# A graph-network layer with a fallback: where each engine's ending stands in its instruction stream

### What is the reference?

```python
h = maximum(layernorm(x), 0)                            # 500 x 256
layer_input = relu(bn(h))
msg = relu(bn(layer_input[src] @ w1 + b1))              # 16500 x 64
kern = relu(edge_attr @ kw1 + kb1) @ kw2 + kb2          # 16500 x (65*64)
kern = kern.reshape(-1, 65, 64)
msg = einsum('ejk,ek->ej', kern[:, 1:, :], msg) + kern[:, 0, :]
update = segment_sum(msg * edge_weight[:, None], dst, num_segments=500)
update = relu(bn(update))                               # 500 x 64
out = x + bn(update @ w2 + b2)                          # 500 x 256
```

### Which lines change?

Before, the comparison asks for a flag above zero, the body of the condition holds the fallback sweeps, and the ending follows behind both paths. After, the comparison asks for a flag below one; its body holds the engine's ending, and an else part holds the fallback sweeps and a second copy of the ending. An engine with a zero flag thus comes to its ending without leaving the line of its instructions, and passes over the else part behind its ending. The instructions of the ending and their waits are the same. GpSimd has no ending.

```diff
-        def sweeps(eng, sweep, after=None):
-            sweep(0)
+        def load_flag(eng):
             eng.wait_ge(flag_ready, 1)
-            missed = eng.value_load(flag[0:1, 0:1], min_val=0, max_val=P)
-            with eng.If(missed > 0):
+            return eng.value_load(flag[0:1, 0:1], min_val=0, max_val=P)
+
+        def finish(eng, missed, sweep, ending=None, redo=None):
+            with eng.If(missed < 1):
+                if ending:
+                    ending()
+            with eng.Else():
                 with eng.Fori(1, SWEEPS + 1) as s:
                     eng.wait_ge(sweep_done, s)
                     sweep(s)
                 eng.wait_ge(sweep_done, SWEEPS + 1)
-                if after:
-                    after()
+                if redo:
+                    redo()
+                if ending:
+                    ending()
             eng.end_ifs()
...
@@ gpsimd
-            sweeps(pool, sweep)
+            sweep(0)
+            missed = load_flag(pool)
+            finish(pool, missed, sweep)
@@ scalar: the loops that were behind sweeps(act, sweep) are now ending()
+            sweep(0)
+            missed = load_flag(act)
+            def ending():
...
+            finish(act, missed, sweep, ending)
@@ vector: the same with the additions to outs
+            with dve.If(missed < 1):
+                ending()
+            with dve.Else():
...
+                ending()
             dve.end_ifs()
@@ tensor
-            sweeps(pe, sweep, after=redo_first_half)
-            pe.wait_ge(first_half_made, 1)
-            pe.sem_inc(u_done, 1)
...
+            def ending():
+                pe.wait_ge(first_half_made, 1)
+                pe.sem_inc(u_done, 1)
+                sum_halves(0)
+                pe.wait_ge(sweep_done, 1)
+                update(1, range(OUT_AFTER))
+                out_rows(0)
+                update(1, range(OUT_AFTER, UPD_STEPS)).then_inc(u_done, 1)
+                sum_halves(1)
+                out_rows(1)
+            sweep(0)
+            missed = load_flag(pe)
+            finish(pe, missed, sweep, ending, redo_first_half)
```

More of the change, by code:

```diff
@@ L461, in _ @@
             act.wait_ge(index_ready, 1)
[L462 to L474, removed]
+            sweep(0)
+            missed = load_flag(act)
+            def ending():
+                for c in range(2):
+                    act.wait_ge(u_done, c + 1)
+                    nc.scalar.copy(usum[:, c], pr[:, :, c * P:c * P + NP]).then_inc(halves_copied, 1)
+                    act.wait_ge(halves_summed, c + 1)
+                    nc.scalar.activation(updt[:, c * NP:(c + 1) * NP], pf[:, c, 0:NP], ACT.Relu,
+                                         scale=scl[:, UPD:UPD + 1], bias=bia[:, UPD:UPD + 1]).then_inc(updt_ready, 1)
+                for c in range(2):
+                    act.wait_ge(out_ready, 2 * c + 2)
+                    act.dma_start(out_rows_of[rest, c], outs[rest, c]).then_inc(out_sent, 16)
+            finish(act, missed, sweep, ending)
         @block.vector
@@ L687, in _ @@
             dve.sem_inc(sweep_done, 1)
-            dve.wait_ge(flag_ready, 1)
-            missed = dve.value_load(flag[0:1, 0:1], min_val=0, max_val=P)
-            with dve.If(missed > 0):
+            missed = load_flag(dve)
+            def ending():
+                dve.wait_ge(xb_ready, 1)
+                for c in range(NC):
+                    dve.wait_ge(out_mm, c + 1)
+                    nc.vector.tensor_tensor(outs[:, c // 2, c % 2, :], xs[:, c // 2, c % 2, :],
+                                            pa[0:NP, c, 0:D], ALU.add).then_inc(out_ready, 1)
+            with dve.If(missed < 1):
+                ending()
+            with dve.Else():
                 dve.wait_ge(first_half_made, 1)
```

### Where does the old version spend its time?

The page is one execution under the profiler, slowest core; times in us unless marked ns, Lnnn a source line. Parts: engine busy times, 40 slices in busy tenths (PEclk is TensorE's granted clock), DMA queues, the critical chain, the costliest instruction groups (busy, mean ns, idle before and its releaser), DMA issues.

```text
span 134.4 us, 4645 instructions
## 1 busy us (share of the span) xinstructions
PE 107.8 (80%) x1577; PEld 88.8 (66%) x1577; DVE 93.6 (70%) x332; ACT 58.5 (44%) x200; POOL 73.2 (54%) x74
## 2 busy tenths in 40 slices
PE   0017996769959999989999989789999999647960
PEld 0013131458849889769979979688989999536730
DVE  6578649908874688799699699699699688600201
ACT  6946129466370438436539453523533453020020
POOL 8500000788787788777788777777877773000000
PEclk9999999999995999999999999999999999975797
DMA  4979995735982169888221741121212121000022
GB/s 135 279 260 294 395 369 177 254 116 106 276 349 56 46 177 354 148 232 349 56 59 46 154 107 51 46 62 40 62 40 63 39 71 39 7 7 7 0 81 76
DMA packets 6428, 18.43 MB, mean 137 GB/s; under 512 B 1540, under 2 KB 2052, under 8 KB 5890
## 3 DMA queue, kind: packets, MB, share of 16 engines
q1 hardware_dynamic: 3088, 10.91, 22.6%
q0 software_dynamic: 2656, 6.36, 19.8%
q10 hardware_dynamic: 658, 0.82, 2.0%
HBM read 19.16 MB, written 1.02 MB: 150 GB/s over the span
## 4 chain that ended last, share of the span: by engine, by line
PE 37%; POOL 18%; issue 14%; DVE 11%; DMA 10%; DVEq 4%; ACT 2%; PEld 1%; PEldq 0%; ACTq 0%; POOLq 0%
POOL sg L331 17%; PE pa L867 11%; PE pr L820 7%; PE pf L839 7%; DMA sg<-m_table,gidx 5%; DVE am L636 4%; DMA xs<-in_x 3%; PE pa L756 3%; DMA m_table<-mtab 3%; PE pa L870 2%; DVE oh L597 2%; PE pr L726 2%; DVE rhs L612 2%; PE pf L750 2%; DVEq L619 1%
## 5 line engine op out<-in xcount | busy, mean ns | idle before, releaser
L331 POOL DMA_INDIRECT sg<-m_table,gidx x65 | 66.6, 1025 | 38.3 <-DMA m_table<-mtab 18.8
L409 ACT ACTIVATE sm<-pf,par 128x64 f32<-128x64 f32 x128 | 29.7, 314 | 44.1 <-PE pf L839 35.6
L636 DVE TENSOR_TENSOR am<-am,pa 128x140 f32 x129 | 37.9, 293 | 14.7 <-PE pa L870 9.7
L839 PE MATMUL pf<-m,oh 125*128 125x64 bf16 x768 | 28.1, 194 | 0.5 <-DVE oh L597 0.5
L839 PEld LDWEIGHTS pf<-m,oh 125*128 125x128 bf16 x768 | 26.8, 101 | 1.9 <-issue 1.9
L612 DVE TENSOR_TENSOR rhs<-rq,wa 128x264 f32<-128x264 f32 (+1 forms) x65 | 27.4, 424 | 0.6 <-ACT rq L400 0.3
L597 DVE TENSOR_TENSOR oh<-srcb,nid 125x512 bf16<-125x512 f16 (+1 forms) x60 | 25.9, 434 | 0.2 <-issue 0.2
L867 PE MATMUL pa<-rhs,sg 128*128 128x132 f32 x130 | 23.1, 301 | 3.5 <-DMA sg<-m_table,gidx 2.4
L867 PE MATMUL pa<-rhs,sm 128*128 128x132 f32 x128 | 22.8, 302 | 1.1 <-DVE am L636 1.1
L867 PEld LDWEIGHTS pa<-rhs,sg 128*128 128x128 f32 x130 | 17.5, 193 | 7.8 <-issue 4.6
L870 PEld LDWEIGHTS pa<-wsel,rq 128*128 128x128 f32 x130 | 20.2, 195 | 0.0
(11 more groups left out here) (101 smaller groups left out, 70.0 us busy)
## 6 DMA issues: line engine op xcount, KB each, us to landing
ea<-in_ea_t SPq DMA_DIRECT2D x8, 512.0 KB, 13.5
ea<-in_ea_t SPq DMA_DIRECT2D x4, 1024.0 KB, 5.1
srcb<-in_src_row POOLq DMA_DIRECT2D x4, 512.0 KB, 9.4
sg<-m_table,gidx POOLq DMA_INDIRECT x65
kbd<-in_kmat SPq DMA_DIRECT2D x2, 384.0 KB
xs<-in_x SPq DMA_DIRECT2D x1, 448.0 KB
m_table<-mtab ACTq DMA_DIRECT2D x1, 448.0 KB
out_x<-h SPq DMA_DIRECT2D x2, 224.0 KB
```

What stands on the lines that cost most here:

```text
L331: pool.indirect_dma_start(out=sg[:, slot, t, :], out_offset=None, in_=table, in_offset=bass.IndirectOffsetOnAxis(ap=gidx[:, t0 + t:t0 + t ...
L409: ins = nc.scalar.activation(sm[:, pq, t, b, :], pf[:, pq, t * H:(t + 1) * H], ACT.Copy, scale=par[:, ds(tile + t, 1), b])
L636: nc.vector.tensor_tensor(win, win, got.rearrange("p (c a) -> p c a", a=HALVES), ALU.add).then_inc(added, 1)
L839: ins = nc.tensor.matmul(pf[:, pq, t * H:(t + 1) * H], oh[:, slot, c, t * P:(t + 1) * P], m3[:, c, part, :], start=c == 0 and part == 0, s ...
```

### How long did it take before?

| quantity | before |
| --- | --- |
| time, median of 3 runs | 137.28 us (136.91 to 137.70) |
| the profiled execution | 136.19 us, span 134.4 us |
| PE (TensorE matmul) busy | 107.8 us, 80% of the span |
| DVE (VectorE) busy | 93.6 us, 70% |
| POOL (GpSimd) busy | 73.2 us, 54% |
| ACT (ScalarE) busy | 58.5 us, 44% |
| PE, busy tenths in the last 8 of 40 slices | 9 9 6 4 7 9 6 0 |
| granted TensorE clock, tenths, in the same slices | 9 9 9 5 7 9 7 (last 7) |

### What happened to the run time?

| quantity | before | after |
| --- | --- | --- |
| time, median of 4 runs | 137.49 us (136.91 to 141.43) | 131.87 us (129.24 to 134.08) |
| the profiled execution | 136.19 us, span 134.4 us | 130.91 us, span 129.1 us |
| PE busy | 107.8 us | 104.7 us |
| PE, busy tenths in the last 8 slices | 9 9 6 4 7 9 6 0 | 9 9 9 9 5 9 5 0 |
| granted clock, the same slices, tenths | 9 9 9 7 5 7 9 7 | 9 9 9 9 9 9 9 7 |

In the page of the kernel before, the clock in the fifth slice from the end is 7 tenths, as here; the table ahead of the prediction has a 9 there.

The account below looks back on a forecast made before the run. It took the kernel as bound by a chain over engines from TensorE's last matmul of the sweep. 2.1 + 2.0 + 0.4 + 0.4 - 0.5 = 4.4 us gave 132.9 us, with caution 133.2 us, range 131.7 to 135.7 us.

Parts of the forecast that it names:

- 0.3 us of caution: Added to the forecast time, 132.9 to 133.2 us, since the clock may yet fall for part of the stretch.
- the 0.5 us charged for the branch behind the ending: ScalarE's branch over the else part, after its last store near 132.07 us: 2.7 us again, ending 0.5 us behind the old end.
- the 2.4 us for the first 48 matmuls of the update: Two gains in the update's first 48 matmuls: 2.0 us from the clock, 0.4 us from half the 0.81 us gap.
- not all of the standstill of 2.74 us would come back: Between sweep and update: VectorE's last addition ends at 117.92 us, so the update starts near 118.1, not 120.21 us, gaining 2.1 us.
- the standstill also costs clock: Behind TensorE's pause the clock is 0.50, a matmul 64 ns against 30 ns at 0.99; with short pauses it should hold.
- the low clock cost the first 48 matmuls of the update 2.0 us: From 120.21 us on, gap left out, the 48 matmuls would take some 1.8 us instead of 3.8 us, gaining 2.0 us.
- half of the 0.81 us gap among them would come back: Second TensorE gap, in the ending: half of its 0.81 us counted as gain, 0.4 us in the sum.
- the first output rows would gain 0.4 us: In the output rows behind the update's first 48 matmuls, the held clock was to gain some 0.4 us.
- The rival: At TensorE's comparison: falling through costs as much as branching; gap and low clock stay, 137.9 us; no chance of its own.

### Why was the prediction right in its mechanism and too small in its size?

The main cause of the gain is that TensorE no longer branches over the long code of the fallback between the sweep and the ending. With the new layout on TensorE alone, and the three other engines as before, the stretch from TensorE's last matmul of the sweep to the end took 12.57 us, against 12.66 us with the whole change and 18.03 us before. With the old layout and the branch kept, but only one instruction in the body that it skips, the standstill of 2.74 us was gone too. So it is not the taken branch as such, nor the comparison, but the length of what the branch skips. The Trainium skill, "Runtime: NRT & Kernel Launch", in its section "Instruction fetch mechanics", says that instructions are fetched ahead only in sequence, and that a taken branch to a target outside what is held waits for a fetch. The two runs agree with that, by 2.74 us over the fallback and no gap over one instruction. No view of the trace ties a fetch to the standstill, and how far a branch may reach was not tried.

The prediction said 133.2 us, from 131.7 to 135.7, out of a sum of 4.4 us less 0.3 us of caution, 4.1 us in all. The profiled executions differ by 5.3 us, which gives 131.9 us, just inside the range; the ratio of the times stands for 7.2 us (5.1 to 9.4) and gives 130.1 us, below it. The mechanism was right. What failed is the size of two terms of the sum: the 0.5 us charged for the branch behind the ending, which cost nothing, and the 2.4 us for the first 48 matmuls of the update, which gave 2.73 us; the 0.3 us taken off for a clock that might fall was not lost in the profiled execution either. Step by step:

- That not all of the standstill of 2.74 us would come back, since the second half of the update waits for VectorE's last addition: right. The update started 2.1 us earlier, as said, directly behind VectorE's signal. One thing that it had not seen: the ending's first signal went out before the last matmul of the sweep had ended, so the copy and the first sum were done with over a microsecond to spare.
- That the standstill also costs clock, and that the clock would hold without it: right in the profiled execution, at 1.00 where it had been 0.50. Of the other executions of the changed kernel there is no trace; their mean granted clock over the whole span was 0.993 in one and 0.967 and 0.968 in two, against 0.995 in the profiled one, and where it fell is not shown. With a standstill of 2.7 us put back into the changed kernel, without any branch, the clock was 0.50 again and the stretch to the end rose by 4.56 us: 2.13 us by the later start and 2.39 us by slower matmuls. With TensorE kept busy through a shorter delay of 1.9 us, the clock stayed at 1.00 and only the 1.1 us of later start were lost.
- That the low clock cost the first 48 matmuls of the update 2.0 us, and that half of the 0.81 us gap among them would come back, 2.4 us together: too small, they gave back 2.73 us. The split was off as well. At the low clock but with no branch, the 48 took 3.12 us, not 3.8 us; the clock is worth 1.24 us of them, and the branch's aftermath 1.49 us, the gap and more. With a taken branch over one instruction and the clock at 0.56 they took 3.08 us, so the aftermath too goes with the long branch. A branch over the fallback thus slowed TensorE twice, in front of the first instruction and again some matmuls later.
- That the branch behind the ending would put 0.5 us on the end, on ScalarE: wrong, and the largest miss. (From the issue of its last store at 132.07 us, 2.7 us end 0.4 us behind the old end of 134.4 us, so the term was also rounded up.) ScalarE, for which 2.7 us were assumed after TensorE's example, was through 0.4 us behind its last store (126.8 to 127.2 us). TensorE and VectorE did pay, until 128.6 and 128.5 us, but began earlier; the last store landed at 128.7 us, and from its issue to the end it took 2.35 us, against 2.33 us before. The price was hidden. With TensorE alone changed, TensorE was through only 0.1 us behind the landing of the last store, and the end came no later for it.
- That the first output rows would gain 0.4 us: they gave 0.52 us.

The measured parts make 2.10 + 2.73 + 0.52 + 0.02 = 5.37 us (the last is the rest of the update and the end together); against the sum of 4.4 us, 0.5 us are the branch at the end that cost nothing, 0.33 us the update, 0.12 us the output rows. The caution of 0.3 us, for a clock that might yet fall, had a reason: with the branch over one instruction, a pause of TensorE of 1.24 us, no longer than in the changed kernel (1.28 us), was followed by a clock of 0.56 in the profiled execution, at a cost of 1.56 us. The rival, that a comparison holds TensorE up as long when it falls through, is refuted: falling through took 86 ns. (Its time should have been 137.8 us and not 137.9 us: 137.28 us and the 0.5 us.)

Not settled is the difference between the 5.3 us of the traces and the middle of the measured interval, 7.2 us. The interval holds 5.3 us (its edge is 5.1), so no second cause is needed, but none is ruled out. With TensorE alone changed, a tail shorter by 5.5 us stood beside a ratio of 0.955, which is 6.1 us of 137.28 us.

### What carries over to other kernels?

Put the path that is taken directly behind the comparison and the rare one into the else part, above all on the engine whose next instruction the end hangs on: the branch over the fallback cost TensorE 2.74 us, another 1.5 us of slow issue in the work behind it, and half the clock (0.50) for its first 48 matmuls and the output rows. The branch that is left is best placed where something else is waited for, here behind the ending, where the last store takes 2 us to land. Price a standstill of TensorE by its length on the chain plus the slower matmuls behind it, and price a far branch engine by engine, from that engine's own rows.

### What did the runs show of the hardware that was not expected?

- The branch behind the ending cost ScalarE 0.4 us and TensorE and VectorE some 2 to 3 us (VectorE's last addition ended at 126.34 us and it went on at 128.5 us; TensorE's last matmul ended at 125.56 us and it went on at 128.6 us). Why ScalarE pays less is not shown; a shorter fallback would fit, but no run varied it.
- After the branch over the fallback TensorE came to a second gap of 0.81 us, 14 matmuls into the update; after a standstill of the same length without a branch, and after a branch over one instruction, there was none.
- After nearly the same pause between the sweep and the update (1.28 us in the changed kernel, 1.30 us with TensorE alone changed, 1.24 us with the branch over one instruction) the granted clock held at 1.00 in the first two and was 0.56 over the update's first 48 matmuls in the third, in one profiled execution each. In the 12 us ahead of the pause TensorE was busy without a break at a clock of 1.00 in all three; why the clock fell in the third is open.
- TensorE's sequencer sends a signal that hangs on no matmul while earlier matmuls still run: ScalarE's copy began at 116.04 us, and the last matmul of the sweep at 116.16 us.
